# Output projections of the last group in the banks of the attention's outputs, and all small jobs placed anew

**Trace summary.** How to read it: one execution, slowest core, us unless ns; L and a number is a source line. 1 busy time by engine, 2 the same in 40 slices (tenths; PEclk the granted TensorE clock), 3 DMA queues, 4 the chain that set the end, 5 groups by cost and what they waited for, 6 DMA issues and landing times.

```text
span 188.6 us, 2596 instructions; the slowest of 8 cores (186.4 to 188.6 us)
## 1 busy us (share of the span) xinstructions
PE 177.1 (94%) x836; PEld 138.3 (73%) x836; DVE 154.7 (82%) x321; ACT 116.5 (62%) x227; POOL 45.3 (24%) x77
## 2 busy tenths in 40 slices
PE   6899999999999999999999999969899999889993
PEld 3565858477888888777776787648687877889982
DVE  2468789896999988998989998999899978886261
ACT  3067699789767694776792677587947450348220
POOL 0114865428820000049500225001130000200000
PEclk9999999999999999999999999999999999999999
DMA  6899940007254000000000067952889400000000
GB/s 133 216 342 344 360 156 3 0 0 199 112 155 151 0 7 0 5 0 0 2 7 0 3 100 165 240 109 20 148 156 208 90 0 0 3 0 0 0 31 28
DMA packets 6781, 16.47 MB, mean 87 GB/s; under 512 B 2672, under 2 KB 3184, under 8 KB 6640
## 3 DMA queue, kind: packets, MB, share of 16 engines
q0 software_dynamic: 1584, 8.65, 21.0%
q1 hardware_dynamic: 5184, 7.65, 13.6%
HBM read 15.99 MB, written 0.31 MB: 86 GB/s over the span
## 4 chain that ended last, share of the span: by engine, by line
PE 62%; DVE 19%; DMA 8%; issue 4%; ACT 2%; SPq 2%; POOL 2%; DVEq 0%; ACTq 0%; POOLq 0%
PE pO L1137 14%; PE pS L1115 14%; PE pS L1078 6%; DVE acc L772 4%; PE pO L1091 4%; DMA wmod_sb<-in_wmod 3%; PE pX L1043 3%; DMA z_back<-sums 3%; DVE psums L928 3%; PE pS L1021 3%; DVE plo L918 3%; PE pX L1021 2%; POOL root_y L366 2%; DMA sums<-z_parts 2%; PE pS L1006 1%
## 5 line engine op out<-in xcount | busy, mean ns | idle before, releaser
L1115 PE MATMUL pS<-qT,kT 128*128 128x512 f32 x192 | 51.2, 401 | 0.3 <-DVE qT L706 0.3
L587 ACT ACTIVATE phi<-pS 128x1024 fp32r<-128x1024 f32 x32 | 33.1, 1034 | 22.2 <-PE pS L1115 22.2
L1115 PEld LDWEIGHTS pS<-qT,kT 128*128 128x128 f32 x192 | 35.8, 188 | 9.4 <-issue 1.2
L918 DVE TENSOR_TENSOR plo<-p,phi 128x1024 fp32r<-128x1024 f32 x32 | 38.9, 1221 | 1.1 <-ACT p L593 0.9
L1137 PE MATMUL pO<-phi,v 128*128 128x512 f32 x128 | 36.2, 404 | 0.0
L593 ACT ACTIVATE p<-pS 128x1024 f32<-128x1024 f32 x32 | 33.0, 1031 | 0.4 <-DVE psums L928 0.4
L928 DVE TENSOR_TENSOR psums<-psums,p 128x1024 f32<-128x1024 f32 x24 | 29.3, 1220 | 0.2
L1137 PEld LDWEIGHTS pO<-phi,v 128*128 128x128 f32 x128 | 23.9, 188 | 5.2 <-ACT phi L587 0.2
L366 POOL TENSOR_TENSOR root_y<-root_v,pool_c 128x2 f32<-128x2 f32 (+2 forms) x12 | 10.8, 903 | 54.5 <-DVE root_v L641 52.1
L1137 PE MATMUL pO<-plo,v 128*128 128x512 f32 x64 | 20.0, 394 | 0.0
L1137 PEld LDWEIGHTS pO<-plo,v 128*128 128x128 f32 x64 | 11.8, 188 | 3.5 <-DVE plo L918 1.0
(11 more groups left out here) (214 smaller groups left out, 311.8 us busy)
## 6 DMA issues: line engine op xcount, KB each, us to landing
w_hi<-in_w POOLq DMA_DIRECT2D x4, 704.0 KB, 6.7
w_lo<-in_w POOLq DMA_DIRECT2D x4, 704.0 KB, 7.9
wq_sb<-in_wq SPq DMA_DIRECT2D x4, 512.0 KB, 10.3
wout_sb<-in_wout SPq DMA_DIRECT2D x4, 512.0 KB, 14.3
w_hi<-in_w POOLq DMA_DIRECT2D x1, 1408.0 KB, 8.4
wmod_sb<-in_wmod SPq DMA_DIRECT2D x2, 512.0 KB, 10.3
x_rest<-in_x SPq DMA_DIRECT2D x3, 256.0 KB, 9.3
w_lo<-in_w POOLq DMA_DIRECT2D x1, 768.0 KB, 10.0
```

Source lines behind the costliest of these rows:

```text
L587: nc.scalar.activation(phi[:, t % 3, :].rearrange("p (c n) -> p c n", c=CH), src, ACT.Exp, scale=16.0).then_inc(phi_ready, 1)
L918: nc.vector.tensor_tensor(plo[:, t % 2, :], p32[:, t % 3, :], phi[:, t % 3, :], ALU.subtract).then_inc(plo_ready, 1)
L1115: mm = pe.matmul(pS[t % 2][:, c, :], kT[:, a, j * P:(j + 1) * P], qT[:, g % 2, m, c * BANK:(c + 1) * BANK], start=(s == 0), stop=(s == 2))
```

**Timings so far.**

| | before |
|---|---|
| time, median of 3 runs (lowest to highest) | 190.09 us (190.05 to 190.97) |
| profiled execution: its own time | 190.39 us |
| profiled execution: span of the slowest core, and of all | 188.6 us (186.4 to 188.6) |
| busy: TensorE, VectorE, ScalarE, GpSimd | 177.1, 154.7, 116.5, 45.3 us |
| chain that ended last: TensorE, VectorE, DMA, issue | 62%, 19%, 8%, 4% |
| granted TensorE clock, by core | 0.998 to 1.000 |

**Reference program.**

```python
# per batch element: x is 1024 x 256; sa, ca, ga, sb, cb, gb come from silu(c) @ wmod
h = layernorm(x) * (1 + ca) + sa
xn = layernorm(h) * g_norm
q = xn @ Wq                      # 16 heads of 128
k, v = split(xn @ Wkv)           # one head of 128 each
q, k = l2norm(q) * 4, l2norm(k) * 4
attn = softmax(q @ k.T)          # over 1024 keys
x = x + ga * (layernorm((attn @ v) @ Wout) * g_out)
h = layernorm(x) * (1 + cb) + sb
top2 = softmax(top_k(h @ router_w.T, 2))
x = x + gb * sum over the two experts e of weight * (silu(gate_e) * up_e) @ w2[e].T
```

**Modification.**

`JOB_BANKS` knows two more names, `P0` and `P1`, for the same two banks as `O0` and `O1` (those of `pO`), with semaphores of their own, for jobs after the attention. `wo30` and `wo33` are placed in `P0`; the first `down` of a tile waits until the jobs of its bank have been read. Besides this, the order and place of nearly all small jobs are new in the lists of all four engines, and most have other banks. What each job computes is unchanged.

```diff
--- before.py
+++ after.py
@@ -48,10 +48,10 @@
 
 
 JOB_BANKS = (
-    "ca:S10 cs:S11 xt0:X me0:S00 wm:O1 vr0:S11 xt1:S01 qp00:S00 me1:Y qp01:S01 kv0:S11 xt2:S10 vr1:O1 kv1:X kv2:O1 vr2:O0 qt00:Y xt3:S10 "
-    "qp10:S00 qp11:S10 vr3:O0 xt4:S01 qt01:S11 kv3:Y kt0:S11 kt1:O0 vr4:S01 kv4:S00 qt10:S11 mod1:X mod2:S01 kt2:S10 kt3:O1 qp20:X qt11:O1 "
-    "kt4:O0 qp21:Y qt20:X qt21:Y wo00:X wo01:Y wo02:X wo03:Y qp30:X qp31:Y wo10:X wo11:Y wo12:X qt30:Y wo13:X qt31:X ht0:X lg0:Y wo20:Y "
-    "wo21:X wo22:X wo23:Y z30:X z31:Y wo30:X wo31:Y wo32:X wo33:Y at00:Y ht1:X lg1:X at01:Y at02:X at10:Y at11:X at12:X").split()
+    "ca:S10 cs:S00 xt0:O1 xt1:O0 me0:S10 wm:X me1:O0 qp00:S10 vr0:O0 vr1:Y xt2:O1 kv0:S01 kv1:S00 qp01:O0 kv2:O1 qt00:S11 vr2:S10 qp10:Y "
+    "xt3:X qp11:S11 xt4:O0 vr3:S10 kv3:X qt01:S10 vr4:S01 kt0:S00 kv4:O0 kt1:S01 kt2:S00 mod1:O1 qt10:S00 mod2:Y kt3:O1 qt11:S10 qp20:X "
+    "kt4:O0 qp21:Y qt20:X qt21:Y wo00:X wo01:Y wo02:X wo03:Y qp30:X qp31:Y wo10:Y wo11:X wo12:Y wo13:X qt30:Y qt31:X ht0:X lg0:Y wo20:X "
+    "wo21:Y wo22:Y wo23:X z30:X z31:Y wo30:P0 wo31:Y wo32:X wo33:P0 at00:Y at01:X ht1:Y lg1:Y at02:Y at10:Y at11:X at12:Y").split()
 BANK_JOBS = {}
 for _pair in JOB_BANKS:
     _job, _bank = _pair.split(":")
@@ -77,39 +77,38 @@
 
 FIRST_TILES = (0, 1, 2, 4, 6)
 UNITS = ((0,), (1,), (2, 3), (4, 5), (6, 7))
-POOL_ORDER = ["a0", "a1", "q00", "a2", "k0", "q01", "k1", "k2", "q10", "q11", "k3", "k4", "wh0", "wh1", "q20", "q21", "wh2", "wh3", "q30", "q31",
-              "c0", "wl0", "d0", "vh", "wl1", "wl2", "wl3", "vl", "c1", "d1"]
+POOL_ORDER = ["a0", "a1", "q00", "a2", "q01", "k0", "k1", "k2", "q10", "q11", "k3", "k4", "q20", "q21", "wh0", "wh1", "q30", "q31", "wh2", "c0",
+              "wl0", "wh3", "vh", "wl1", "d0", "wl2", "wl3", "vl", "c1", "d1"]
 ROOTS = [name for name in POOL_ORDER if name[0] in "akcd"]
 POOL_ROOTS = [name for name in POOL_ORDER if name[0] == "q"]
 WIDEST = 4
 
 
-PE_START = ["zeroa4", "ca", "cs", "xt0", "zerob1", "zeroc1", "me0", "wm", "vr0", "xt1", "qp00", "me1", "qp01", "kv0", "xt2", "vr1", "kv1", "kv2",
-            "vr2", "qt00", "xt3", "qp10", "qp11", "vr3", "xt4", "qt01", "kv3", "kt0", "kt1", "vr4", "kv4", "qt10", "mod1", "mod2", "kt2", "kt3",
-            "qp20"]
-PE_FIRST = ["qt11", "kt4"]
-PE_MID = {10: ["wo00", "wo01"], 11: ["wo02"], 12: ["qp30"], 17: ["wo10", "wo11"], 18: ["qt30", "wo13"], 21: ["qt31"], 25: ["ht0"],
-          26: ["wo20", "wo21"], 27: ["wo22", "wo23"], 30: ["up0"]}
-PE_AT = {0: ["qp21"], 9: ["qt20", "qt21"], 11: ["wo03"], 14: ["qp31"], 17: ["wo12"], 25: ["lg0"],
-         32: ["z30", "z31", "wo30", "wo31", "wo32", "wo33", "up1", "up2", "at00", "up3", "down00", "ht1", "lg1", "at01", "up4", "at02", "up5", "down01", "up6", "down02", "at10", "at11", "up7", "down10", "at12", "down11", "down12"]}
-
-ACT_START = ["xt0", "gw", "xg0", "za2", "xt1", "qp00", "qp01", "kv0", "xt2", "kv1", "za3", "qt00", "kv2", "xt3", "vh0", "qp10", "za4", "qp11",
-             "qt01", "xt4", "vh1", "kt0", "kv3", "kt1", "vh2", "xg1", "kv4", "qt10", "mod1", "vh3", "vh4", "kt2", "kt3", "mod2", "qp20"]
-ACT_MID = {0: ["qt11"], 1: ["kt4"], 9: ["oc0"], 10: ["qt20", "qt21"], 13: ["qp30"], 26: ["ht0", "wn2"]}
-ACT_AT = {1: ["qp21"], 12: ["wn0"], 15: ["qp31"], 17: ["oc1"], 18: ["wn1", "qt30"], 22: ["qt31"], 25: ["oc2"], 26: ["ex0"], 27: ["wn3", "vn"],
-          29: ["hh0"]}
-ACT_END = ["oc3", "silu0", "silu1", "silu2", "at00", "silu3", "ht1", "hh1", "at01", "ex1", "silu4", "at02", "silu5", "silu6", "at10", "at11",
+PE_START = ["zeroa4", "ca", "cs", "xt0", "zerob1", "xt1", "zeroc1", "me0", "wm", "me1", "qp00", "vr0", "vr1", "xt2", "kv0", "kv1", "qp01", "kv2",
+            "qt00", "vr2", "qp10", "xt3", "qp11", "xt4", "vr3", "kv3", "qt01", "vr4", "kt0", "kv4", "kt1", "kt2", "mod1", "qt10", "mod2", "kt3",
+            "qt11"]
+PE_FIRST = ["qp20"]
+PE_MID = {1: ["qp21"], 7: ["qt20"], 10: ["wo00", "wo01"], 11: ["qp30"], 15: ["qp31"], 18: ["wo10", "wo11", "wo12", "wo13", "qt30", "qt31"],
+          26: ["ht0", "lg0"], 27: ["wo22", "wo23"]}
+PE_AT = {0: ["kt4"], 7: ["qt21"], 10: ["wo02", "wo03"], 26: ["wo20", "wo21"], 31: ["up0"],
+         32: ["z30", "z31", "wo30", "wo31", "wo32", "wo33", "up1", "up2", "at00", "up3", "at01", "down00", "ht1", "down01", "lg1", "up4", "at02", "up5", "up6", "down02", "at10", "at11", "up7", "down10", "at12", "down11", "down12"]}
+
+ACT_START = ["gw", "xt0", "xt1", "xg0", "za2", "qp00", "xt2", "kv0", "qp01", "kv1", "kv2", "qt00", "za3", "za4", "xt3", "qp10", "xg1", "vh0", "vh1",
+             "xt4", "qp11", "kv3", "kt0", "vh2", "kv4", "kt1", "kt2", "qt01", "qt10", "mod1", "vh3", "mod2", "qt11", "vh4", "kt3"]
+ACT_MID = {1: ["qp20"], 9: ["qt21", "oc0"], 12: ["qp30"], 25: ["oc2"], 26: ["ex0", "wn3", "hh0"]}
+ACT_AT = {0: ["kt4"], 1: ["qp21"], 7: ["qt20"], 16: ["qp31"], 17: ["oc1"], 18: ["wn0", "wn1", "qt30", "qt31"], 21: ["wn2"], 25: ["ht0"], 26: ["vn"]}
+ACT_END = ["oc3", "silu0", "silu1", "silu2", "at00", "at01", "ht1", "hh1", "silu3", "ex1", "silu4", "at02", "silu5", "silu6", "at10", "at11",
            "silu7", "at12"]
 
-DVE_START = ["zo0", "cs", "sr", "ca", "st2", ">a1", "me0", "zo1", "<a1", "st3", "vr0", "st4", "ws", "me1", ">a2", ">k0", "vr1", "qs00", "<a2", "<k0",
-             ">k1", "vr2", "qt00", ">k2", "ks0", "vl0", "<k1", "ks1", "qs01", "<k2", "vr3", "ks2", "qt01", "qs10", "kt0", "vr4", "vl1", "vl2", ">k3",
-             "qs11", ">k4", "<k3", "ks3", "<k4", "ks4", "vl3", "qt10", "vl4", "kt1", "kt2", "kt3", "rows", "qt11", "kt4"]
-DVE_MID = {7: ["qs21"], 9: ["qt20", "qt21"], 11: ["wo02", "wo03"], 18: ["wo12"], 19: ["<c0"], 20: ["<d0"], 25: ["lg0"], 26: ["wo22", "wo23"],
-           28: ["hl0"]}
-DVE_AT = {0: ["qs20"], 7: ["s0"], 9: ["y0", "wo00", "wo01"], 15: ["s1", "qs30", "qs31"], 17: ["y1", "wo10", "wo11"], 18: ["wo13", ">c0"],
-          19: ["qt30", "x0", ">d0"], 21: ["qt31"], 23: ["s2", "m0"], 25: ["y2", "rw0", "wo20", "wo21"]}
-DVE_END = ["z30", "z31", "wo30", "wo31", "wo32", "wo33", ">c1", "gated0", "gated1", "<c1", "x1", ">d1", "at00", "<d1", "m1", "gated2", "gated3",
-           "hl1", "lg1", "rw1", "at01", "gated4", "gated5", "at02", "gated6", "at11", "at10", "out0", "gated7", "at12", "out1"]
+DVE_START = ["zo0", "zo1", "ca", "cs", "st2", ">a1", "me0", "<a1", "me1", "st3", "vr0", "st4", "ws", "vr1", ">a2", ">k0", "qs00", ">k1", "<a2",
+             "qt00", "vr2", ">k2", "qs01", "<k0", "<k1", "ks0", "ks1", "sr", "<k2", "vl0", "vr3", "vl1", "ks2", "vr4", "kt0", "vl2", "qs10", ">k3",
+             "kt1", ">k4", "kt2", "qs11", "qt01", "<k3", "ks3", "qt10", "<k4", "ks4", "vl3", "qt11", "vl4", "rows", "kt3", "kt4"]
+DVE_MID = {4: ["qs20"], 9: ["y0", "wo00", "wo01"], 10: ["wo03"], 18: ["y1", "wo10", "wo11", "wo12", "wo13", ">c0", "qt30", "qt31", "<c0", "x0"],
+           26: ["wo22", "wo23"], 30: ["hl0"]}
+DVE_AT = {5: ["qs21"], 7: ["s0", "qt20", "qt21"], 9: ["wo02"], 15: ["s1"], 16: ["qs30", "qs31"], 23: ["s2", ">d0"], 24: ["<d0", "m0"],
+          25: ["lg0", "y2", "rw0", "wo20", "wo21"]}
+DVE_END = ["z30", "z31", "wo30", "wo31", "wo32", "wo33", ">c1", "gated0", "gated1", "<c1", "x1", ">d1", "gated2", "at00", "<d1", "m1", "at01", "hl1",
+           "lg1", "gated3", "rw1", "gated4", "gated5", "at02", "gated6", "at11", "at10", "out0", "gated7", "at12", "out1"]
 
 
 def block_program(nc, x_wide, wq, wkv, wout, g_out, w1, w2, wmod, consts, sums, out):
@@ -207,7 +206,7 @@
         pX = ctx.enter_context(nc.psum_tensor("pX", [P, BANK], F32))
         pY = ctx.enter_context(nc.psum_tensor("pY", [P, BANK], F32))
         bank = {"X": pX[:, :], "Y": pY[:, :], "O0": pO[:, 0, :], "O1": pO[:, 1, :],
-                "S00": pS[0][:, 0, :], "S01": pS[0][:, 1, :], "S10": pS[1][:, 0, :], "S11": pS[1][:, 1, :]}
+                "S00": pS[0][:, 0, :], "S01": pS[0][:, 1, :], "S10": pS[1][:, 0, :], "S11": pS[1][:, 1, :], "P0": pO[:, 0, :], "P1": pO[:, 1, :]}
 
         def place(job):
             return bank[BANK_OF[job]]
@@ -1085,6 +1084,11 @@
 
                     pe.wait_ge(o_ready, CH * GROUPS)
                     pe.wait_ge(dma_w2_lo, 32)
+                if i == 0:
+
+                    bank_name = f"P{t}"
+                    if bank_name in BANK_JOBS:
+                        pe.wait_ge(bank_free[bank_name], len(BANK_JOBS[bank_name]))
                 pe.wait_ge(free(f"at{t}{i}"), nth(f"at{t}{i}"))
                 for r in range(4 * i, min(4 * i + 4, RT)):
                     for q, (a_part, w_part) in enumerate(((aT, w2_hi), (aT, w2_lo), (aT_lo, w2_hi))):
```

**After the run.** Change in run time: +2.6%.

| | before | after |
|---|---|---|
| time, median (lowest to highest) | 190.24 us (190.05 to 190.97), 6 runs | 197.25 us (194.6 to 199.36), 6 runs |
| profiled execution: its own time; span of the slowest core, and of all | 190.39; 188.6 us (186.4 to 188.6) | 195.18; 193.4 us (187.8 to 193.4) |
| granted TensorE clock, by core | 0.998 to 1.000 | 0.980 to 1.000 |
| chain that ended last: TensorE, VectorE, DMA | 62%, 19%, 8% | 56%, 17%, 15% |

The changed kernel is slower: ratio 1.026, with a 95% interval of 1.0226 to 1.0293. The median of 197.25 us is higher than that ratio says, since in three of its six executions two cores of one die ran at a mean clock of 0.91 or 0.92, and the comparison leaves those out; the other three took 194.6, 195.18 and 196.1 us.

The account below looks back on a forecast made before the run. From 9 us TensorE was taken to have little room, and from 86 to 136 us VectorE's chain to bound. The terms: 190.1 - 0.4 - 1.3 - 0.4 + 0.5 + 0.4 = 188.9 us, range 187.5 to 190.6.

Parts of the forecast that it names:

- Y1 and y2 now come later, so about 1.5 us of the wait for `z_back` goes: VectorE's chain, 86 to 136 us: of 1.7 us waited in three places about 1.5 goes; with the `z_end` wait, -1.3 together.
- The new order of the prologue gives nothing: In the prologue, the same matrix work is done in another order, so it was given no gain.
- The 1.6 us that ht0 waited for `z_end` shrink: This wait shrinks by as much of the `z_back` saving as arrives; both together were put at -1.3 us.
- The banks of `pO` give 0.4 us: Last projections: TensorE runs four back to back, VectorE's adds join without 0.20 and 0.31 us gaps, gated0 comes earlier: -0.4 us.
- Lg1 no longer waits 0.6 us for hT: Lg1 now has down01 ahead of it, which hides part of the 0.6 us wait for hT: -0.4 us.
- The exponential costs 0.5 us ahead of rw0: Rw0 now comes right behind lg0 and y2 and waits for the exponential: +0.5 us.
- Some 8 us of VectorE work in step 18 cost 0.4 us: Step 18 holds this work in one lump ahead of plo: +0.4 us by estimate.
- The named way to slower: M0 behind one more plo and psums, plus step 18's lump: TensorE waits about 2 us longer for ht0; 191.1 us.

**Why the prediction was wrong.**

The prediction said 188.9 us (187.5 to 190.6), with faster as the likeliest. Measured was a ratio of 1.026, about 195 us.

**The main cause.** The new placement also moved two loads of expert weights, 704 KB each, on GpSimd's queue: one from about 52 to about 95 us, beside the small loads into `z_back` of group 1 on SyncE's queue, and one from just behind those of group 2 to just ahead of the last of them. The last load into `z_back` then took 5.5 and 7.3 us on the slowest core, where before it took 2.6 and 3.4, and VectorE waited up to 5.8 us in all instead of 1.7. TensorE, which needs VectorE's adds to free the PSUM banks X and Y, stood still for up to 2.2 and 2.7 us on that core. Its clock there was then granted at half (0.50) for about 3 us after each gap. With the loads kept clear of these two `z_back` (all four pieces of w_hi issued at about 55 us, w_lo piece 2 at about 115) and everything else as changed, the kernel took 189.46 us against 191.25 before, ratio 0.9898. With one such load moved into the same place in the kernel before, and nothing else, it took 1.0125 times as long. The Trainium skill states how the queues share the hardware: in "DMA: Bandwidth & Descriptors", section "Issuing engines are not separate DMA queues", DMAs of the sync and gpsimd engines end up on the same 16 DMA engines and interleave; the 5.5 us for 4 KB beside 704 KB agree with it.

Step by step:

- **"Y1 and y2 now come later, so about 1.5 us of the wait for `z_back` goes."** This is the step that failed. It took the landing times of before as given, and looked only at when VectorE asks. GpSimd's list, in the same diff, moves the piece w_hi 2 behind the last query norms, and ScalarE's list lets w_lo 2 go as soon as the root of the second norm is done, about 1 us earlier against the sums. The wait grew instead of shrinking, to between 3.3 and 5.8 us by core. Later places do help where nothing holds the loads up: with the weight loads kept clear, VectorE asked for the sums of groups 1 and 2 some 7.4 and 8.5 us after it began the reduction that makes them (`z_parts`), where before it was 6.6 and 7.5 on core 5, and did not wait. The kernel then gained 1.8 us over before, where the prediction's sum has 1.2. That the two are near is in part luck, as the terms of -0.4 for hT and +0.5 for the exponential both missed and cancel.
- **The new order of the prologue gives nothing.** Nearly so: the reduction of the sums of group 1 began at 92.35 us before and 92.15 after (median of the cores of one execution each).
- **The 1.6 us that ht0 waited for `z_end` shrink.** Right: TensorE's matmuls wait for it on no core of the changed kernel. TensorE's idle time from 118 to 130 us fell from 1.94 to 0.48 us on core 5.
- **The banks of `pO` give 0.4 us.** Right in the trace: 0.36 us from the first `z_sums` to the first gated product with the banks alone. In the time it is a ratio of 0.9988, inside the noise.
- **Lg1 no longer waits 0.6 us for hT.** It doesn't, but lg0 now waits 0.5 us in the same way, so nothing was won.
- **The exponential costs 0.5 us ahead of rw0.** It did not: in the changed kernel the exponential was done at 133.9 us, under the wait for `z_back` that ended at 137.1, and with the loads kept clear the list of waits has none for it.
- **Some 8 us of VectorE work in step 18 cost 0.4 us.** About right: with the loads kept clear TensorE is idle 1.03 us from 100 to 118 us, before 0.68. Other jobs moved in that stretch too, so the 0.35 us are not the lump's alone.
- **The named way to slower, that ht0 waits about 2 us longer for `z_end`, gives 191.1 us.** It did not occur. (188.9 plus 2 us is 190.9, so the 191.1 is not what its own terms add up to.) The time did end on that side, through a way the prediction did not name.
- **The clock.** The prediction had no term for it. In one execution of the changed kernel, core 5 with gaps of 1.2 and 2.0 us and a mean clock of 1.000 spanned 188.3 us, and core 1 with 2.2 and 2.7 us and 0.980 spanned 193.4. Of the 5.1 us between them, 0.7 were there before the first gap and 1.7 are the longer gaps; the 2.7 us that are left are an estimate of what the clock cost core 1. The stretch from the sums of group 1 to those of group 2 agrees: it took 31.9 us on core 0 (a gap of 2.1 us at the full clock), 33.4 on core 1 (2.2 us, then half the clock), and 30.2 on every core with the loads kept clear. The kernel's time is that of the slowest of eight.

What stays open is the granted clock of 0.81. With just the two loads moved, the cores at full clock spanned 185 to 188 us, but in the profiled execution four cores granted 0.81 from about 116 us to the end, in each of the other four executions two or four cores had the mean clock that goes with it (0.92 to 0.93), and the time was 193.67 us. On the chip of that run, the three kernels with the changed job lists and one or both loads moved had such cores in 13 of 15 executions. The kernel before with one load moved had none in 5, and the kernel before itself had one such execution in 7, at means of 0.82 to 0.84. So the changed lists may bring the 0.81 with them. With three pieces moved it was not seen, in four executions on another chip. Whether the burst of loads at 110 us, TensorE's density in the new lists or the chip makes the difference was not settled, and so the gain of 1.0% is shown for that one chip only. The ratio of 1.026 doesn't rest on it.

**What to carry to other kernels.**

When a change places work anew, read its DMA issues first: for each small load that an engine waits for, list the large loads that the diff puts next to it on any queue, and take its landing time from a stretch with that traffic, not from the old place. Then ask how much slack there is before such a wait reaches TensorE: for the sums of group 0 VectorE could wait up to 1.7 us at no cost, and waits of 2.5 to 3.0 us cost 0.7 to 1.1; in groups 1 and 2 of the changed kernel its waits of 0.7 to 2.9 us stopped TensorE for 0.9 to 2.7. Such a gap can be priced twice, by its length and by half a clock behind it on some cores, and the time goes by the worst of eight. A gain that lies in another list of the same diff can be had separately: here 1.0%, on one chip, once three issues were moved.

**What the runs showed of the hardware.**

Gaps of TensorE of 1.97, 2.25 and 2.69 us in the changed kernel were followed by about 3 us at a clock of 0.50 (1.2 GHz), gaps of 1.23, 2.00 and 2.46 us in the same execution were not, nor was one of 2.9 us with only w_hi piece 2 moved. So the length of one gap did not decide it, and what does is not shown. Besides the full and the half clock there is a third level: 0.81, held without a break from 116 us to the end on four cores with the two loads moved. The Trainium skill, "TensorE: Matmul & The Clock Gate", section "Seeing it yourself", describes a limit of current that takes a whole die to 13/16 of the clock, 81.2%; the level agrees with the 0.81 here. That the whole die goes there does not agree: with the two loads moved, one execution had cores 0 and 1 at a mean clock of 0.925, the mean that 0.81 from 116 us on gave in the profiled one, and their neighbours 2 and 3 at 0.997 and 1.000. The measurement decides: it can be two cores of a die.
